# Split weights saved to a DRAM scratch in the first sequence and loaded from there in the other three

## The diff under test

In the first sequence each half is loaded and split as before, and GpSimd, after its subtraction, also issues a transfer of both parts of the half (1 MB) to a DRAM scratch. ScalarE's copy into a place waits for the transfer out of that place to have landed. In the other three sequences there is no copy and no subtraction: SyncE loads both parts (1 MB) from the scratch straight into the place, when TensorE has freed it. The order of SyncE's loads follows the order in which places come free. The first sequence is written out of the loop on ScalarE, VectorE and TensorE, so that there are three pieces of code: first, loop of two, last. GpSimd keeps two operations for each later sequence.

```diff
+        scratch = nc.dram_tensor("split_weights", (NHALF, P, 2, HALF), F32, kind="Internal").ap()
...
+        def w_place(n):
+            region, half = PLACE[n]
+            return w[:, region, :, half * HALF:(half + 1) * HALF].bitcast(F32)
+
         def w_wait(eng, b, n):
-            eng.wait_ge(w_ready, b * NHALF + (n + 1 + W_CREDIT))
+            if is_first(b):
+                eng.wait_ge(w_ready, n + 1)
+            else:
+                eng.wait_ge(w_in[PLACE[n]], b * (16 * USES[PLACE[n]]) + 16 * (TURN[n] + 1))
...
+            def load_split(b, n, freed, count):
+                wait_apart(sp, freed, count)
+                sp.dma_start(w_place(n), scratch[n]).then_inc(w_in[PLACE[n]], 16)
...
+            def load_unit(b, u):
+                for half in range(2):
+                    n = unit_half(u, half)
+                    if u == 0:
+                        load_split(b, n, v_done, b * H + H)
+                    elif u == 1:
+                        load_split(b, n, k_done, b * H + (H - 1 + half))
+                    elif u < 6:
+                        load_split(b, n, y_done, b * Y_PIECES + (u - 1 if u < 5 else Y_PIECES))
+                    elif u < 10:
+                        load_split(b, n, f_done, b * KC + 4 * (u - 5))
+                    else:
+                        load_split(b, n, y2_done, b * C + (Y2_CREDIT + u - 9))
...
+            def sequence(b, last=False):
+                load_v(b, 0)
+                load_qk(b, 0)
+                load_qk(b, 1)
+                store(b - 1)
+                if not last:
+                    wait_apart(sp, xm_ready, b + 1)
+                    load_x(b + 1)
+                for h in range(2, H):
+                    if h % QUAD == 2 and h < 14:
+                        load_v(b, h // QUAD + 1)
+                    if h == 14:
+                        load_unit(b, 0)
+                    load_qk(b, h)
+                load_unit(b, 1)
+                load_unit(b, 2)
+                if not last:
+                    wait_apart(sp, pt_done, b * (H * NT) + H * NT)
+                    load_x_again(b + 1)
+                for u in range(3, NUNIT):
+                    load_unit(b, u)
...
-            def split_lo(b, n):
+            def split_lo(n):
                 region, half = PLACE[n]
                 span = slice(half * HALF, (half + 1) * HALF)
-                pool.wait_ge(w_hi, b * NHALF + (n + 1))
+                pool.wait_ge(w_hi, n + 1)
                 nc.gpsimd.tensor_tensor(w[:, region, 1, span], wraw[:, n % 2, :],
                                         w[:, region, 0, span].bitcast(F32), ALU.subtract)\
                     .then_inc(w_ready, 1)
+                pool.wait_ge(w_ready, n + 1)
+                nc.gpsimd.dma_start(scratch[n], w_place(n)).then_inc(w_saved[PLACE[n]], 16)
...
             def split_hi(b, n, freed, count):
+                if not is_first(b):
+                    return
                 region, half = PLACE[n]
                 act_e.wait_ge(freed, count)
-                act_e.wait_ge(raw_in[n % 2], b * (16 * NHALF // 2) + 16 * (n // 2 + 1))
+                if TURN[n]:
+                    act_e.wait_ge(w_saved[PLACE[n]], 16 * TURN[n])
+                act_e.wait_ge(raw_in[n % 2], 16 * (n // 2 + 1))
                 nc.scalar.copy(w[:, region, 0, half * HALF:(half + 1) * HALF], wraw[:, n % 2, :])\
                     .then_inc(w_hi, 1)
```

More of the change, by code:

```diff
@@ L134, with turns, is_first @@
 PLACE = places()
+PLACES = [(region, half) for region in range(2) for half in range(2)]
+def turns():
+    turn, uses = {}, dict.fromkeys(PLACES, 0)
+    for n in range(NHALF):
+        turn[n] = uses[PLACE[n]]
+        uses[PLACE[n]] += 1
+    return turn, uses
+TURN, USES = turns()
+def is_first(b):
+    return isinstance(b, int) and b == 0
 def block_kernel(nc, x, cond, weights, ada_w, cols, out):
@@ L236, in block_kernel @@
         w_hi, w_ready = sem("w_hi"), sem("w_ready")
+        w_saved = {place: sem(f"w_saved{place[0]}{place[1]}") for place in PLACES}
+        w_in = {place: sem(f"w_in{place[0]}{place[1]}") for place in PLACES}
         ada_done = sem("ada_done")
@@ L258, in block_kernel @@
         waits_met = sem("waits_met")
-        W_CREDIT = 2
         STORE_CREDIT = 16
@@ L277, in wait_apart @@
             eng.sem_inc(waits_met, 1)
+        def w_place(n):
+            region, half = PLACE[n]
+            return w[:, region, :, half * HALF:(half + 1) * HALF].bitcast(F32)
         def w_wait(eng, b, n):
-            eng.wait_ge(w_ready, b * NHALF + (n + 1 + W_CREDIT))
+            if is_first(b):
+                eng.wait_ge(w_ready, n + 1)
+            else:
+                eng.wait_ge(w_in[PLACE[n]], b * (16 * USES[PLACE[n]]) + 16 * (TURN[n] + 1))
         @block.sync
         def _(sp):
-            pairs = weights.rearrange("(m s) p n -> m s p n", s=2)
@@ L288, in load_halves, with load_raw @@
[L288 to L294, removed]
+            def load_raw(lo, hi):
+                for n in range(lo, hi):
+                    if n >= 2:
+                        sp.wait_ge(w_ready, n - 1)
+                    sp.dma_start(wraw[:, n % 2, :], weights[n]).then_inc(raw_in[n % 2], 16)
@@ new lines, in load_split, with load_v, load_qk @@
+            def load_split(b, n, freed, count):
+                wait_apart(sp, freed, count)
+                sp.dma_start(w_place(n), scratch[n]).then_inc(w_in[PLACE[n]], 16)
+            def load_v(b, q):
+                for j in range(2):
+                    if q:
+                        load_split(b, v_half(q, j), v_done, b * H + QUAD * q)
+                    else:
+                        load_split(b, v_half(q, j), y2_done, b * C + (Y2_CREDIT - 1))
+            def load_qk(b, h):
+                if h >= 2:
+                    load_split(b, qk_half(h), k_done, b * H + (h - 1))
+                else:
+                    load_split(b, qk_half(h), y2_done, b * C + Y2_CREDIT)
@@ L307, in store, with first_sequence @@
                     .then_inc(out_stored, 16)
[L309 to L312, removed]
+            def first_sequence():
+                load_raw(0, 4)
+                wait_apart(sp, xm_ready, 1)
+                load_x(1)
+                load_raw(4, NQKV + 6)
+                wait_apart(sp, pt_done, H * NT)
+                load_x_again(1)
+                load_raw(NQKV + 6, NHALF)
+                for place in PLACES:
+                    sp.wait_ge(w_saved[place], 16 * USES[place])
+            def sequence(b, last=False):
[3 more added lines that the diff above has]
+                store(b - 1)
                 if not last:
@@ L315, in sequence @@
                     load_x(b + 1)
-                load_halves(b, 4, NQKV + 6)
+                for h in range(2, H):
[6 more added lines that the diff above has]
+                load_unit(b, 2)
                 if not last:
@@ L320, in sequence @@
                     load_x_again(b + 1)
-                load_halves(b, NQKV + 6, NHALF)
+                for u in range(3, NUNIT):
+                    load_unit(b, u)
             sp.sem_inc(out_stored, STORE_CREDIT)
+            for place in PLACES:
+                sp.sem_inc(w_in[place], 16 * USES[place])
             sp.dma_start(small[:, :], cols).then_inc(small_in, 16)
@@ L328, in _ @@
             load_x_again(0)
-            sequence(0, first=True)
+            first_sequence()
             with sp.Fori(1, B - 1) as b:
@@ L347, in _ @@
                                     base=0, pattern=[[1, P]], channel_multiplier=-1).then_inc(consts_ready, 1)
-            pool.sem_inc(w_ready, W_CREDIT)
             def clear_diagonal(t):
@@ L371, in add_greater, with first_sequence @@
                 nc.gpsimd.tensor_tensor(x_rows, x_rows, gtm[:, :], ALU.add).then_inc(x_gt_ready, 1)
-            def sequence(b, last=False):
+            def first_sequence():
                 for n in range(NHALF):
[L375 to L379, removed]
+                    if n == unit_half(NUNIT - 1, 0):
+                        add_greater(1)
+                    if n == qk_half(5):
+                        clear_diagonal(1)
+                    split_lo(n)
             clear_diagonal(0)
             add_greater(0)
-            with pool.Fori(0, B - 1) as b:
-                sequence(b)
-            sequence(B - 1, last=True)
+            first_sequence()
+            with pool.Fori(1, B - 1) as b:
+                clear_diagonal(b + 1)
+                add_greater(b + 1)
         @block.scalar
@@ L578, in _ @@
             ln_hi(0, ada1[:, 0:C], ada1[:, C:2 * C])
-            with act_e.Fori(0, B - 1) as b:
+            sequence(0)
+            with act_e.Fori(1, B - 1) as b:
                 sequence(b)
@@ L911, in _ @@
             V.memset(newt[:, :], 0.0).then_inc(o_lo, 1)
-            with dve.Fori(0, B - 1) as b:
+            sequence(0)
+            with dve.Fori(1, B - 1) as b:
                 sequence(b)
@@ L1152, in _ @@
             transpose_z(0)
```

(3 more changed lines are left out.)

## The program it belongs to

```python
x, s = (4, 512, 512), (4, 512, 1)          # and cond (4, 512)
adj = s * cond[:, None, :] * softmax(x) / sqrt(512)     # diagonal set to -inf
x = x + top_k_mask(adj.reshape(4, -1), 5120)

ada = cond @ ada_w + ada_b                  # six parts: shift, scale, gate, twice
x1 = ln(x) * (1 + scale1) + shift1
q, k, v = split(x1 @ qkv_w + qkv_b)         # 16 heads of 128
attn = softmax(q @ k.T * 128 ** -0.5) @ v
x3 = x + gate1 * (attn @ out_w + out_b)
x2 = ln(x3) * (1 + scale2) + shift2
h = gelu(x2 @ ffn_w1 + ffn_b1)
x = x + x3 + gate2 * (h @ ffn_w2 + ffn_b2)
```

## Where the time went without the edit

| what | value |
|---|---|
| median of three runs | 1821.23 us |
| span of the profiled execution | 1818.5 us |
| TensorE busy | 1647.5 us, 91% of the span |
| VectorE busy | 1282.7 us, 71% |
| ScalarE busy | 986.5 us, 54% |
| GpSimd busy | 492.9 us, 27% |
| DMA | 122.33 MB, mean 67 GB/s |
| subtraction for the low part, GpSimd | 192 times, 2441 ns each, 467.8 us |
| copy for the high part, ScalarE | 192 times, 1046 ns each, 199.4 us |
| scaling of `prob`, VectorE, 520 to 955 us | 475 / 478 / 1735 ns (min / median / max) |
| the same over the whole span | mean 515 ns |
| starts of L923 matmuls, three apart, in the projection of a head | 779.18, 779.86, 780.54 us |

### One profiled run, no edit

How to read it: one execution, slowest core, us unless ns; L and a number is a source line. 1 busy time by engine, 2 the same in 40 slices (tenths; PEclk the granted TensorE clock), 3 DMA queues, 4 the chain that set the end, 5 groups by cost and what they waited for, 6 DMA issues and landing times.

```text
span 1818.5 us, 25190 instructions
## 1 busy us (share of the span) xinstructions
PE 1647.5 (91%) x8264; PEld 1370.2 (75%) x8264; DVE 1282.7 (71%) x2544; ACT 986.5 (54%) x1761; POOL 492.9 (27%) x209
## 2 busy tenths in 40 slices
PE   1839899999988989999897989999998999999998
PEld 0737788888666878888775778888866788888887
DVE  6776877767883887776885687776798467666441
ACT  3525556655824556664762555665582555654370
POOL 0022212213352222123342231222434212221342
PEclk9999999999999999999998999999999999999999
DMA  5011111112223111012223111111222211111221
GB/s 215 1 54 65 50 36 59 59 58 82 82 82 112 36 58 57 26 59 92 71 92 123 47 47 36 58 59 59 82 82 93 81 36 52 54 59 47 81 83 68
DMA packets 30804, 122.33 MB, mean 67 GB/s; under 512 B 3409, under 2 KB 3537, under 8 KB 28625
## 3 DMA queue, kind: packets, MB, share of 16 engines
q1 hardware_dynamic: 30672, 120.67, 19.4%
HBM read 116.46 MB, written 4.19 MB: 66 GB/s over the span
## 4 chain that ended last, share of the span: by engine, by line
PE 40%; issue 32%; DVE 12%; POOL 12%; ACT 3%; DVEq 1%; DMA 0%; POOLq 0%; ACTq 0%; SPq 0%
PE bank L921 12%; PE bank L923 12%; PE bank L922 12%; POOL w L362 11%; PE bank L1006 4%; DVE tb L592 2%; DVE prob L765 1%; DVEq L760 1%; DVE act L789 1%; DVE adj L678 1%; ACT prob L481 1%; DVE cand L653 1%; DVE rowmax L756 0%; PE bank L1032 0%; ACT adj L394 0%
## 5 line engine op out<-in xcount | busy, mean ns | idle before, releaser
L362 POOL TENSOR_TENSOR w<-wraw,w 128x1024 fp32r<-128x1024 f32 x192 | 467.8, 2441 | 1194.8 <-ACT w L424 1194.7
L921 PE MATMUL bank<-xT,w 128*128 128x512 f32 (+1 forms) x832 | 316.8, 381 | 11.7 <-DVE xT L717 10.5
L923 PE MATMUL bank<-xT,w 128*128 128x512 f32 (+1 forms) x832 | 310.4, 373 | 0.0
L922 PE MATMUL bank<-xT,w 128*128 128x512 f32 (+1 forms) x832 | 310.3, 373 | 0.0
L481 ACT ACTIVATE prob<-bank,nbias 128x512 f32<-128x512 f32 x256 | 176.6, 690 | 212.8 <-DVE nbias L762 212.8
L424 ACT CAST w<-wraw 128x1024 fp32r<-128x1024 f32 x192 | 199.4, 1046 | 86.3 <-PE bank L923 59.4
L921 PE MATMUL bank<-act,w 128*128 128x512 f32 (+1 forms) x576 | 219.3, 381 | 0.9 <-DVE act L727 0.8
L923 PE MATMUL bank<-act,w 128*128 128x512 f32 (+1 forms) x576 | 212.3, 369 | 0.0
L922 PE MATMUL bank<-act,w 128*128 128x512 f32 (+1 forms) x576 | 212.2, 368 | 0.0
L773 DVE TENSOR_TENSOR probT<-bank,probT 128x512 fp32r<-128x512 f32 x256 | 160.3, 685 | 56.1 <-ACT probT L491 55.7
L921 PEld LDWEIGHTS bank<-xT,w 128*128 128x128 f32 x832 | 156.5, 188 | 39.4 <-DVE xT L717 9.2
(11 more groups left out here) (114 smaller groups left out, 3032.9 us busy)
## 6 DMA issues: line engine op xcount, KB each, us to landing
wraw<-weights_in SPq DMA_DIRECT2D x192, 512.0 KB, 3.2
adaw<-ada_w_in SPq DMA_DIRECT2D x4, 1536.0 KB, 14.5
adj<-x_in SPq DMA_DIRECT2D x4, 1024.0 KB, 6.4
xr<-x_in SPq DMA_DIRECT2D x4, 1024.0 KB, 4.8
out<-x SPq DMA_DIRECT2D x4, 1024.0 KB, 4.5
tb<-cond_in SPq DMA_DIRECT2D x4, 256.0 KB, 7.2
small<-cols_in SPq DMA_DIRECT2D x1, 64.0 KB, 1.8
```

The costliest lines, as they stand in the source:

```text
L362: nc.gpsimd.tensor_tensor(w[:, region, 1, span], wraw[:, n % 2, :], w[:, region, 0, span].bitcast(F32), ALU.subtract)\
L921: pe.matmul(dst, w_hi_ap, x_hi_ap, start=first, stop=False)
L922: pe.matmul(dst, w_hi_ap, x_lo_ap, start=False, stop=False)
L923: return pe.matmul(dst, w_lo_ap, x_hi_ap, start=False, stop=last)
```

## Forecast, written ahead of the run

The prediction took TensorE to bound every sequence, so gain could only come from its idle 28.5 us per sequence. It summed 1821 - 9 (idle time returned) + 3 (load stalls) + 1 (saves) = 1816 us, range 1799 to 1831 us.

## Measured

Change in run time: -2.7%.

The changed kernel takes 1771.22 us, the median of four runs (1768.72 to 1772.81), against 1820.28 us for the kernel before (four runs, 1817.26 to 1821.27). The ratio is 0.9731 with a 95% interval of 0.9717 to 0.9744: 49 us faster. The profiled execution took 1771.1 us.

A forecast was written before the change was run, and what follows sets the result against it.

The forecast's parts named there:

- TensorE bounds every sequence and the change takes nothing from it.: All sequences: TensorE is the limit, busy 406.5 of 435 us in the second; the removed copies and subtractions lie beside it.
- The gain can only come out of the 28.5 us per sequence in which TensorE idles, and the waits there end with VectorE.: TensorE's idle 28.5 us per sequence: only source of gain; named waits end with VectorE, 9.3 us yT, 7.2 us prob.
- VectorE gets a little faster without GpSimd beside it, 3 us of the 28.5 come back in each of three sequences, 9 us in all.: VectorE beside GpSimd's subtractions: slightly faster without them, with ScalarE's relief returning 3 us in each of three sequences, 9 us.
- The three sequences gain alike.: Three sequences: each was estimated to get back the same 3 us of TensorE's idle time.
- ScalarE's copies sit in front of its exponentials, and part of the gain comes from there.: ScalarE's queue: copies of 1.05 us no longer precede its exponentials; counted within the 9 us, no separate size.
- A load of 1 MB that starts when the place is free stalls TensorE in the output projection, 3 us in all.: Output projection, unit 2: freed only 4.1 us ahead of need, stalling TensorE some 1 us in each of three sequences.
- The saves cost 1 to 2 us in the first sequence.: First sequence: saves share the queues with the raw loads, costing 1 to 2 us.
- The strongest way to a slower kernel: issuing a 1 MB transfer occupies GpSimd for some 4 us.: GpSimd's issues: 4 us each would stall 24 halves behind attention, about 1845 us; slower by over 0.2% had chance 0.25.

## Review

### Why the prediction was wrong

The main cause of the measured 49 us is that GpSimd's subtractions are no longer there to hold up VectorE's instructions in the stretches in which TensorE waits for VectorE. The number that shows it: the kernel before the change, with all copies and raw loads kept and only these subtractions cut to 128 of 1024 columns in sequences two to four, took 1772.6 us against 1771.2 for the change. The other way round, with subtractions of the old size put back into the changed kernel at their old moments, on buffers that nobody reads, it took 1809.6 us, and with ScalarE's copies put back too 1817.7 us, against 1820 before. No wait of TensorE in the kernel before ends with GpSimd: the cost goes through VectorE.

- *TensorE bounds every sequence and the change takes nothing from it.* Right. The matmuls are the same 8264, and in the long stretch of heads the kernels agree (211.4 and 212.7 us).
- *The gain can only come out of the 28.5 us per sequence in which TensorE idles, and the waits there end with VectorE.* Right as to the place, not in full as to the idle time. Where these waits lie, the sequence got shorter: 35.0 to 28.6 us under the attention head beside which VectorE makes the last keys of the next mask, 60.5 to 53.4 us in the MLP, 93.1 to 86.2 us at the transition. TensorE's waits for VectorE's `yT`, `prob` and `tb` fell by 34 us together. But of the 47.4 us between the two spans 14.7 are recorded as busy time (1647.5 to 1632.8 us for the same matmuls). A few of them are the clock's: under the head with the last keys the granted clock was 0.95 before and 1.00 after. The stretches granted half the rate (1.2 GHz) add up to 47.8 us before and 37.3 us after, and half of the difference, some 5 us, is an estimate of what that gave. Counted by starts it is less: 38 matmuls of 128 x 512 before and 25 after started some 0.43 us apart instead of 0.23, which is 2.5 us. The rest of the busy time was not taken apart; modelled durations overlap.
- *VectorE gets a little faster without GpSimd beside it, 3 us of the 28.5 come back in each of three sequences, 9 us in all.* This is the step that failed. The mechanism was right and its size was not: against the 9 us, the subtractions are worth 47 us when they are cut in the kernel before (some 3 us of it lie in the first sequence, which has them in full, and are mostly the clock's), and 38 us when they are put back into the changed one. The only figure given for it was the scaling of `prob`, whose mean of 515 ns is only 8% over its median. That instruction is little touched. From 520 to 1390 us the subtraction for the low part of `act` had a mean of 1379 ns before and 688 after, the move of `cand` 395 and 159 ns. Over the whole span VectorE's same 2544 instructions lost 78 us of busy time. A median beside the maximum of these lines (691 and 2771 ns for `act`, 160 and 2184 ns for `cand`) would have shown it in the profile before.
- *The three sequences gain alike.* Wrong too. The last one gained nothing over its main stretch (347.8 and 349.5 us); no next mask is made beside it. The gain sits in the two middle sequences and in the transitions out of the first three, the largest piece in the one into the last sequence (75.6 to 63.6 us).
- *ScalarE's copies sit in front of its exponentials, and part of the gain comes from there.* A small part: 151 us of copies put back alone cost 5 us (1776.6 us), on top of the subtractions 8.
- *A load of 1 MB that starts when the place is free stalls TensorE in the output projection, 3 us in all.* Right: TensorE's waits for loads from the scratch are three, one in each later sequence, 3.4 us together. The load behind the first of them took 5.2 us.
- *The saves cost 1 to 2 us in the first sequence.* Nearly: its stretch takes 457.3 us against 455.7 in the profiled executions. But behind the first long wait 13 matmuls were at half pace before and 6 after, so an estimate is some 3 us.
- *The strongest way to a slower kernel: issuing a 1 MB transfer occupies GpSimd for some 4 us.* It did not come: the issue occupied GpSimd for 0.68 us.

TensorE's waits in the changed kernel:

```profile
PE bank L1118 <- DVE yT L869: 16.1, 8, 8.0
...
PE bank L1092 <- DVE prob L850: 9.3, 7, 5.3
...
PE bank L1007 <- DMA w<-split_weights: 3.4, 3, 1.3
```

Before, the first two were 29.1 and 23.6 us over the whole span, and the waits for `tb` fell from 61.3 to 54.5 us.

The Trainium skill, "SBUF — State Buffer", section "Who interferes with whom", says that a VectorE instruction with two SBUF inputs contends with a GpSimd instruction that reads SBUF and not with one that only writes it. The runs agree: VectorE's subtraction for `act` took 2377 ns at most with subtractions put back on GpSimd, and 695 with fills in their place, which only write. The same section of the Trainium skill says that a VectorE instruction in a two-port mode contends with GpSimd, and that whoever issues first has the shared ports for its whole instruction while the other fully blocks. The scaling of `prob` was held by both, up to 2098 and 2177 ns; that it runs in such a mode no trace shows. The blocking is seen: an exclusive-or on VectorE that takes 0.69 us by itself took 2.75 under a subtraction of 2.40 on GpSimd.

### What to carry to other kernels

Work on GpSimd that no engine is seen waiting for can still set the time, through VectorE. Look for VectorE instructions of one form whose maximum is far above their median, and ask not how much that adds up to but whether it falls into the stretches in which TensorE waits for VectorE. Judge them by form: two SBUF inputs, one, or PSUM; the group that looks mild says nothing about the others. Preparing weights once and reloading the prepared form paid here by what it took off GpSimd, with the DMA traffic doubled (122 to 248 MB).

### What the runs showed of the hardware that was not expected

- An instruction of one column is held as long as a large one: the move of `cand` takes 0.16 us free and up to 2.18 us under a subtraction. In proportion, small steps lose most by such a hold.
- The instruction that GpSimd runs decides which VectorE instructions are held. A fill of 128 x 2048 (1.8 us) left the two-input subtraction for `act` and the move of `cand` at 695 and 163 ns at most, and held the scaling of `prob` up to 2.18 us.
- When the same subtractions start matters by 21 us: 1831.1 us when they started as soon as the place was free, 1809.6 us behind ScalarE's queue. The granted clock was part of it, a mean of 0.976 against 0.985 over the profiled spans, but not the whole: two runs at nearly the same clock, 0.980 and 0.982, took 1827.0 and 1812.1 us. Which collisions make up the rest was not taken apart.
- The subtraction of 128 x 1024 took 2.44 us with its two inputs in different tiles and 1.94 to 2.01 us, a mean in each of three kernels, with both inputs and the output on one slot of the raw buffer. Why was not tried.
